# The attention mask of a windowed-attention stack: laid into PSUM by TensorE in bfloat16 instead of by ScalarE in float32

## What was changed

The mask is loaded as before, and VectorE makes one bfloat16 copy of it. In every step the scores now begin with two matmuls, one for each bank: the bfloat16 identity against the mask, repeated for four heads (256 columns), with `start=True`. The scores follow with `start=False` as before. ScalarE's mask copy and its semaphore are gone, and the scores wait for the copies of q and k in every step, not only in the first ones. The two matmuls that filled the banks once ahead of the loop are gone too. Apart from that, the layer-norm helper counts its steps on three semaphores where it had one, and can be called without a residual.

```diff
--- before.py
+++ after.py
@@ -853,17 +853,16 @@
                     sp.wait_ge(oa_st, 16 * B * 4 * 16)
 
 
-        def layer_norm(tag, residual, load=None, keep=None, store=None):
+        def layer_norm(tag, residual=None, load=None, keep=None, store=None):
             GT = 8
             with ExitStack() as st:
                 stats = sb(st, f"{tag}_stats", [P, 2, GT, 6])
                 mv = sb(st, f"{tag}_mv", [P, 2, GT, 2])
                 var = sb(st, f"{tag}_var", [P, 2, GT])
                 rstd = sb(st, f"{tag}_rstd", [P, 2, GT])
-
-                moments, var_ok, rstd_ok, normed = (
-                    sem(f"{tag}_{n}") for n in ("moments", "var_ok", "rstd_ok", "normed"))
-                STEPS = 2 * GT + 1
+                stats_ok, mv_ok, var_ok, rstd_ok, normed = (
+                    sem(f"{tag}_{n}") for n in ("stats_ok", "mv_ok", "var_ok", "rstd_ok", "normed"))
+                added = sem(f"{tag}_added") if residual is not None else None
                 kept = sem(f"{tag}_kept") if keep is not None else None
                 loaded = sem(f"{tag}_loaded") if load is not None else None
                 stored = sem(f"{tag}_stored") if store is not None else None
@@ -886,18 +885,19 @@
 
                         def statistics(n, u):
                             tiles = bass.ds(n * GT, GT)
-                            nc.vector.tensor_tensor(X[:, tiles, :], X[:, tiles, :], residual[:, tiles, :],
-                                                    ALU.add).then_inc(moments, 1)
-                            dve.wait_ge(moments, n * STEPS + 1)
+                            if residual is not None:
+                                nc.vector.tensor_tensor(X[:, tiles, :], X[:, tiles, :], residual[:, tiles, :],
+                                                        ALU.add).then_inc(added, 1)
+                                dve.wait_ge(added, n + 1)
+                                nc.vector.memset(pause[:, :], 0.0)
+                            for j in range(GT):
+                                nc.vector.bn_stats(stats[:, u, j, :], X[:, bass.ds(n * GT + j, 1), :]
+                                                   .rearrange("p a c -> p (a c)")).then_inc(stats_ok, 1)
+                            dve.wait_ge(stats_ok, (n + 1) * GT)
                             nc.vector.memset(pause[:, :], 0.0)
                             for j in range(GT):
-                                nc.vector.bn_stats(stats[:, u, j, :], X[:, bass.ds(n * GT + j, 1), :]
-                                                   .rearrange("p a c -> p (a c)")).then_inc(moments, 1)
-                            dve.wait_ge(moments, n * STEPS + GT + 1)
-                            nc.vector.memset(pause[:, :], 0.0)
-                            for j in range(GT):
-                                nc.vector.bn_aggr(mv[:, u, j, :], stats[:, u, j, :]).then_inc(moments, 1)
-                            dve.wait_ge(moments, (n + 1) * STEPS)
+                                nc.vector.bn_aggr(mv[:, u, j, :], stats[:, u, j, :]).then_inc(mv_ok, 1)
+                            dve.wait_ge(mv_ok, (n + 1) * GT)
                             nc.vector.tensor_scalar(var[:, u, :], mv[:, u, :, 1], EPS, None, ALU.add).then_inc(var_ok, 1)
 
                         def normalise(n, u):
@@ -950,7 +950,8 @@
             b1 = sb(st, "b_b1", [P, 6])
             lng, lnb = sb(st, "b_lng", [P, 1]), sb(st, "b_lnb", [P, 1])
             shift_in, shift_over = sb(st, "b_shift_in", [P, P]), sb(st, "b_shift_over", [P, P])
-            masks = sb(st, "b_masks", [P, LT, 2 * WIN])
+            masks0 = sb(st, "b_masks0", [P, LT, 2 * WIN])
+            masks_bf = sb(st, "b_masks_bf", [P, LT, 2 * WIN], BF16)
             sq = sb(st, "b_sq", [P, 2 * 8 * BD])
             ss = sb(st, "b_ss", [P, 2, 16])
             rnorm = sb(st, "b_rnorm", [P, 2, 16])
@@ -999,7 +1000,6 @@
             shift_done = sem("b_shift_done")
             shifted, xn_turned, h_full, y_full = sem("b_shifted"), sem("b_xn_turned"), sem("b_h_full"), sem("b_y_full")
             gel_done, hid_done = sem("b_gel_done"), sem("b_hid_done")
-            masked = sem("b_masked")
 
             wqkv_d, wo_d = T["L0_ffn_Wqkv"], T["L0_ffn_Wo"]
             N_WA, N_LN, N_W1, N_W2 = 3, 2, 5, 3
@@ -1033,8 +1033,8 @@
                         sp.dma_start(t[:, :, :, :].rearrange("p t a d -> p (t a d)"), T[name]).then_inc(c_ld, 16)
                     sp.dma_start(shift_in[:, :], T["shift_in"]).then_inc(c_ld, 16)
                     sp.dma_start(shift_over[:, :], T["shift_over"]).then_inc(c_ld, 16)
-                    sp.dma_start(masks[:, 0, :], T["window_first"]).then_inc(c_ld, 16)
-                    sp.dma_start(masks[:, 1, :], T["window"]).then_inc(c_ld, 16)
+                    sp.dma_start(masks0[:, 0, :], T["window_first"]).then_inc(c_ld, 16)
+                    sp.dma_start(masks0[:, 1, :], T["window"]).then_inc(c_ld, 16)
                     sp.wait_ge(c_ld, 96)
 
                 @block.gpsimd
@@ -1051,6 +1051,8 @@
                 def _(dve):
 
                     nc.vector.memset(xT_parts[64:128, :, 0:1].bitcast(F32), 0.0)
+                    dve.wait_ge(c_ld, 96)
+                    nc.vector.tensor_copy(masks_bf[:, :, :], masks0[:, :, :])
 
 
 
@@ -1343,23 +1345,20 @@
                             pe.wait_ge(k_out, m + 1)
                         pe.wait_ge(exp_done, m)
                         for p in range(4):
-                            if p == 3 and keys:
-
-                                pe.wait_ge(masked, m + 1)
                             last = nc.tensor.transpose(bank_b[:, p * P:(p + 1) * P],
                                                        pr[:, s % 2, p, :, :].rearrange("p a j -> p (a j)"),
                                                        ident[:, :])
                         last.then_inc(p_full, 1)
 
-                    def scores(s, m, behind):
+                    def scores(s, m):
 
                         t = s % 2
-
-
-                        if not behind:
-                            pe.wait_ge(q_out, m)
-                            pe.wait_ge(k_out, m)
-                            pe.wait_ge(masked, m)
+                        pe.wait_ge(q_out, m)
+                        pe.wait_ge(k_out, m)
+                        for j in range(2):
+                            nc.tensor.matmul(bank[3 + j][:, 0:8 * WIN].rearrange("p (h j) -> p h j", h=4),
+                                             ident_bf[:, :], masks_bf[:, t:t + 1, :].broadcast_to((P, 4, 2 * WIN)),
+                                             start=True, stop=False, skip_group_check=True)
                         for p in range(4):
                             for c in range(QB):
                                 for j in range(2):
@@ -1476,7 +1475,7 @@
                             if ok(j + 1):
                                 turn_probs(j + 1, m + 1, ok(j + 2))
                             if ok(j + 2):
-                                scores(j + 2, m + 2, ok(j) and ok(j + 1))
+                                scores(j + 2, m + 2)
                             if j % SEQ == SEQ - 1 and x_follows:
 
                                 pe.wait_ge(t_done, m + 4)
@@ -1499,10 +1498,6 @@
 
                         return (b - 1) % B if isinstance(b, int) else b - 1
 
-
-                    for j in range(2):
-                        nc.tensor.matmul(bank[3 + j][:, 0:8 * WIN].rearrange("p (a c) -> p a c", a=2), ident_bf[:, :],
-                                         ident_bf[:, None, :].broadcast_to((P, 2, P)), start=True, stop=True)
                     one_pass("first", 0, 0, ffn=False, output=False, new_layer=0)
                     one_pass("loop", 0, 0, ffn=False, output=False, new_wo=0)
                     one_pass("loop", 0, 1, output=False, new_ffn=0)
@@ -1579,12 +1574,6 @@
                         p2 = pr[:, s % 2, :, :, :].rearrange("p a j k -> p (a j k)")
                         nc.scalar.activation(p2, p2, ACT.Exp).then_inc(exp_done, 1)
 
-                    def mask(s):
-
-                        nc.scalar.copy(scored.rearrange("p a (h j) -> p a h j", h=4),
-                                       masks[:, s % 2, None, None, :].broadcast_to((P, 2, 4, 2 * WIN))
-                                       ).then_inc(masked, 1)
-
                     def scale_x(f):
                         act.wait_ge(shift_done, f + 1)
                         for t in range(LT):
@@ -1612,8 +1601,6 @@
                                 turned_x(0)
                             if ok(j + 1):
                                 exps(j + 1, m + 1)
-                            if ok(j + 2):
-                                mask(j + 2)
                             if ok(j + 4):
                                 squares(m + 4, before=ok(j + 3))
                             if ok(j + 2):
@@ -1641,7 +1628,6 @@
                             if last_front and j % 2:
                                 high_parts(l + 1, j // 2)
 
```

(2 more changed lines are left out.)

## What the kernel has to compute

```python
def local_attention(q, k, v):
    b, h, n, d = q.shape
    w = WINDOW                                  # 32
    nw = n // w
    bq = q.reshape(b, h, nw, w, d)
    bk = k.reshape(b, h, nw, w, d)
    bv = v.reshape(b, h, nw, w, d)
    bk2, bv2 = (look(bk), look(bv))             # the window before, and the own one
    ...
    mask = (it < jb) | (it > jb + w) | (jb == -1)
    sim = jnp.einsum('bhwie,bhwje->bhwij', bq, bk2) * QK_SCALE
    sim = jnp.where(mask, -jnp.finfo(sim.dtype).max, sim)
    attn = jax.nn.softmax(sim, -1)
    out = jnp.einsum('bhwij,bhwje->bhwie', attn, bv2)
    return out.reshape(b, h, n, d)

for i in range(DEPTH):                          # 6
    x = attn_layer(shift_tokens(x), Wqkv[i], q_scale[i], k_scale[i], Wo[i]) + x
    x = ffn_layer(shift_tokens(x), ln_g[i], ln_b[i], W1[i], b1[i], W2[i], b2[i]) + x
```

## Where the time went without the edit

| what | value |
|---|---|
| time, median of 3 runs | 5477.01 us (5475.16 to 5482.77) |
| the profiled execution: time / span | 5477.01 us / 5474.6 us |
| granted TensorE clock, mean | 0.962 of full speed |
| PE (TensorE matmuls) | 4925.6 us busy, 90% |
| PEld (TensorE weight loads) | 4118.6 us, 75% |
| DVE (VectorE) | 3974.1 us, 73% |
| POOL (GpSimd) | 3425.1 us, 63% |
| ACT (ScalarE) | 3233.6 us, 59% |

### One profiled run, no edit

How to read it: one execution, slowest core, us unless ns; L and a number is a source line. 1 busy time by engine, 2 the same in 40 slices (tenths; PEclk the granted TensorE clock), 3 DMA queues, 4 the chain that set the end, 5 groups by cost and what they waited for, 6 DMA issues and landing times. The chain is left out here.

```text
span 5474.6 us, 208441 instructions
## 1 busy us (share of the span) xinstructions
PE 4925.6 (90%) x85938; PEld 4118.6 (75%) x85938; DVE 3974.1 (73%) x7727; ACT 3233.6 (59%) x6019; POOL 3425.1 (63%) x2161
## 2 busy tenths in 40 slices
PE   5999999994999999999999999999999998588879
PEld 3888888883788788878887888788878887355557
DVE  3666666674888888888888888888888886554443
ACT  1333333332777777777777777777777775465654
POOL 1111111113999999999999999999999996221211
PEclk9999999997999999999999999999999999798888
DMA  1000000001322232223222322232222221000000
GB/s 42 6 4 6 5 5 6 6 4 51 79 62 63 65 82 63 64 63 82 64 63 64 84 64 63 63 84 63 64 62 73 64 63 43 4 0 0 0 5 16
DMA packets 365272, 241.44 MB, mean 44 GB/s; under 512 B 147278, under 2 KB 360924, under 8 KB 364012
## 3 DMA queue, kind: packets, MB, share of 16 engines
q1 hardware_dynamic: 362428, 232.91, 17.4%
q10 hardware_dynamic: 2480, 3.02, 0.2%
HBM read 24.58 MB, written 4.21 MB: 5 GB/s over the span
## 5 line engine op out<-in xcount | busy, mean ns | idle before, releaser
L1189 POOL TENSOR_TENSOR b_rnorm<-b_ss,neghalf 128x16 f32<-128x16 f32 x384 | 1118.4, 2913 | 55.6 <-DVE b_ss L1699 44.8
L1185 POOL TENSOR_TENSOR b_rot<-b_t 128x1024 f32<-128x1024 f32 x384 | 907.7, 2364 | 101.6 <-DVE b_t L1688 96.4
L1686 DVE TENSOR_TENSOR b_t<-psum,b_cosg 128x1024 f32<-128x1024 f32 x384 | 470.3, 1225 | 462.5 <-ACT b_sq L1557 456.6
L1194 POOL TENSOR_TENSOR b_qk<-b_rot,b_rnorm 128x1024 f32<-128x1024 f32 x384 | 731.8, 1906 | 57.9 <-POOL b_rnorm L1189 6.4
L365 POOL TENSOR_TENSOR a_k_diag<-a_k_parts,a_head_rows 128x1024 fp32r<-128x1024 f32 x64 | 119.9, 1896 | 749.5 <-PE psum L502 678.9
L1557 ACT ACTIVATE b_sq<-psum 128x1024 f32<-128x1024 f32 x384 | 393.3, 1024 | 330.2 <-PE psum L1305 329.9
L1300 PE MATMUL psum<-b_w_hi,b_xT_parts 128*128 128x512 f32 x1152 | 523.7, 455 | 27.4 <-issue 20.1
L1693 DVE TENSOR_REDUCE b_ss<-b_sq 128x16 f32<-128x1024 f32 x384 | 463.9, 1208 | 0.0
L1305 PE MATMUL psum<-b_w_hi,b_xT_parts 128*128 128x512 f32 x1152 | 457.8, 397 | 0.0
L1301 PE MATMUL psum<-b_w_lo,b_xT_parts 128*128 128x512 f32 x1152 | 456.2, 396 | 0.0
L651 ACT ACTIVATE a_probs<-psum,a_nbias 128x256 f32<-128x256 f32 x512 | 195.8, 489 | 395.5 <-DVE a_nbias L723 395.5
(11 more groups left out here) (248 smaller groups left out, 12380.4 us busy)
## 6 DMA issues: line engine op xcount, KB each, us to landing
b_v_win<-b_v SPq DMA_DIRECT2D x2304, 65.0 KB, 2.1
b_v_win<-b_v SPq DMA_DIRECT2D x1152, 32.5 KB, 1.9
oa<-XR SPq DMA_DIRECT2D x1024, 2.0 KB
xcur<-X SPq DMA_DIRECT2D x112, 128.0 KB, 2.0
b_wqkv<-in_L_ffn_Wqkv_dram SPq DMA_DIRECT2D x6, 1536.0 KB, 6.6
b_wo<-in_L_ffn_Wo_dram SPq DMA_DIRECT2D x12, 256.0 KB, 2.9
out_dram<-X SPq DMA_DIRECT2D x8, 256.0 KB, 2.3
b_w<-in_L_ffn_W_dram SPq DMA_DIRECT2D x6, 341.0 KB
```

The lines of the kernel that those rows point to most:

```text
L1185: nc.gpsimd.tensor_tensor(rot[:, i, :, :], t1[:, i, :, :], t2[:, i, :, :], ALU.add).then_inc(rot_done, 1)
L1189: nc.gpsimd.tensor_tensor(rnorm[:, i, :], ss[:, i, :], neghalf[:, :], ALU.pow).then_inc(rn_done, 1)
L1194: nc.gpsimd.tensor_tensor(qk[:, i, :, :], rot[:, i, :, :], rnorm[:, i, :, None].broadcast_to((P, 16, BD)), ALU.mult).then_inc(qk_done, 1)
L1686: nc.vector.tensor_tensor(t14, x4, tab(cosg, slice(0, BD), BD), ALU.mult)
```

## A guess before measuring

The prediction took TensorE to set the pace in the stack. The added matmuls' +104 us less 47 us given back in gelu waits made +57 us, so 5534 us, range 5480 to 5595 us.

## Timing with the edit

The edit cost 0.91% of the run time.

The changed kernel takes 5527.24 us (median of 4 runs, 5525.65 to 5533.41), against 5476.27 us before (median of 4, measured beside it): a ratio of 1.0091, 95% interval [1.0077, 1.0106]. It is slower by some 50 us. The forecast was 5534 us, with 5480 to 5595 us as its range.

What follows compares the result with a forecast made beforehand.

Steps and rivals of the forecast that it cites:

- TensorE is the bound of the stack: In the stack TensorE sets the pace; ScalarE idles 318.8 us before the squares, so most of its 220.2 us copies become idle.
- The price of the pair: Two mask matmuls ahead of the scores, 0.115 us each, lengthen each of 384 steps by 0.27 us, +104 us.
- the 0.04 us added for filling and waits: Part of the 0.27 us a step: 0.04 us for filling and the extra waits, beside 0.23 us for the two matmuls.
- What is given back: In one step of four TensorE's gelu wait absorbs the matmuls and ScalarE comes earlier: about 0.5 us a sequence, 47 us.
- The sum: Whole kernel: +104 us for the pair against 47 us given back, +57 us; slower 0.84.
- The copy of the mask made once, and the layer norm's semaphores: The single bfloat16 mask copy and the layer norm's semaphores, which change nothing in its order, are counted as zero.
- The strongest case for a faster kernel: ScalarE's lateness reaches more steps: 69.8 us and some 45 us saved, pair costs 77 us; about 5440 us, faster 0.08.

## Review

### Why the prediction was right, and where its terms were off

The kernel became slower by about 50 us (5476.27 to 5527.24 us, ratio 1.0091, interval 1.0077 to 1.0106) where 57 us was forecast. **The main cause is the time of two more matmuls in each of 384 steps on TensorE, which already set the length of a step.** With the pair added and a copy of the same size kept on ScalarE, the kernel took 5535.55 us, 60.8 us more than before; with the pair issued twice and no copy it took 5576.80 us, 50 to 56 us more than the changed kernel.

- **TensorE is the bound of the stack: right.** The copy that left ScalarE was 220.2 us busy; 176 us of it turned up as idle time ahead of the squares of q and k (318.8 to 495.0 us). With the copy removed and nothing put in its place (the mask is left out) the kernel took 5460.55 us, only 10 to 14 us less than before.

- **The price of the pair, forecast as 0.27 us a step, 104 us in all: the size was too high.** It is 0.22 us (transposes to scores 0.53 us before, 0.75 us after), 84.5 us in 384 steps. The two matmuls were nearly rightly sized from the projections, 0.115 us each against 0.11 us measured; of the 0.04 us added for filling and waits, for which the prediction had no row, nothing is seen. The 0.09 us that the 64x32 scores start later behind the transposes was there before (0.53 against 0.44 us to another group of full-size matmuls), and it moved behind the pair instead of being paid twice. Leaving the two added semaphore waits out changed nothing that can be told (5519.99 us, ratio 1.0089).

- **What is given back, forecast as 0.5 us in each sequence, 47 us in all: the size was too high, in ScalarE's part of it.** In the turns with a gelu, one in four, TensorE waits for ScalarE between the scores and the feed-forward matmuls that need the gelu, and the whole 0.22 us of the pair falls into this wait: with the pair added and a copy kept, the distance from the scores to these matmuls is 1.37 us in the median where it was 1.58 us, so 96 turns give 21 us. That the pair is absorbed there was right. The rest, 0.5 us less its own price of 0.27 us for the pair, 0.23 us a sequence, was to come from ScalarE being earlier. It came to 0.1 us (1.58 to 1.49 us with the copy alone taken away, and 1.37 to 1.27 us when it is taken away beside the pair): in these turns ScalarE without its copy waits for TensorE's projections before it can square, so 0.11 of the 0.58 us moved the squares, and the chain from them to the gelu has no idle time of its own. The total given back is 1.58 - 1.27 = 0.31 us in 96 turns, 30 us, not 47 us. (The idle time ahead of these matmuls fell by 35 us, 69.8 to 34.7; 5 us of that became longer distances inside the scores and are not won.)

- **The sum.** 84.5 - 30 = 54 us from the distances; 50 us by the ratio, 51 us by the medians. The forecast (104 - 47 = 57 us) came near it because both terms were too high by nearly 20 us in opposite directions: the direction was reasoned, the nearness of the number is in part luck.

- **The copy of the mask made once, and the layer norm's semaphores, counted as zero.** The layer norm in front of the stack and the loads behind it run from 1292.4 us to the first mask load at 1329.3 us before, 36.9 us, and from 1281.1 to 1317.7 us after, 36.6 us. The bfloat16 copy is one instruction of 1.16 us, run once. From the start of the last feed-forward matmul of W1 to the end of the kernel it is 827 us before and 824 us after, the helper's second use among it. So both profiles agree with zero to some us; no run tried these parts alone.

- **The strongest case for a faster kernel, about 5440 us, held to be unlikely (0.08): it was not borne out.** It asked that ScalarE's lateness reach TensorE in more steps than the gelu's. It doesn't: even with no pair at all, removing the copy gives 5460.55 us.

What stays open: in the two profiles the stack itself is 63 us longer, where distances and medians say 50 to 54 us. Of the rest 4 us are single pauses of TensorE of 1.8 to 3.0 us for which the profile shows no cause: 7.7 us in three of them after, 3.9 us in two before. With the two added semaphore waits left out the stack was 49 us longer than before in its profile, with the same distances in a step. The whole runs of one kernel differ by 8 to 22 us from the lowest to the highest, so I take the rest for such scatter, which no run here explains.

### What to carry to other kernels

Work moved from an engine with idle time to the one that sets the pace costs its length in every turn in which that engine doesn't wait, however small: two matmuls of 0.11 us in each of 384 steps lost 61 us, while the 0.58 us copy that they replaced was worth 10 to 14 us. To price a removal, find the first wait behind the removed instruction on its own engine: where the engine waits there for the pacing engine, only the part by which it was late is won. To price an addition on the pacing engine, count the distance between starts, and give back only the turns in which that engine already waits for something that the addition doesn't delay.

### What the runs showed of the hardware that I had not expected

- A group of 64x32 matmuls starts 0.09 us later behind full-size ones than another full-size group does (0.53 against 0.44 us behind four transposes; 0.31 us behind two matmuls that cost 0.22 us). It is paid once at the change, and it is the same behind the float32 transposes and behind the bfloat16 matmuls. No run shows why.
- Changing from float32 transposes to bfloat16 matmuls with another stationary matrix costs nothing that is seen: transposes to the pair 0.44 us, as transposes to transposes.
- ScalarE's switch between exponential and gelu is a table load of 1.28 us, once each way in every sequence, and one of the two is a quarter of the 4.7 us chain that TensorE waits for. The Trainium skill, ScalarE: Activation LUTs, section What ACT_TABLE_LOAD costs, gives 1283 ns for it, and the trace agrees to the nanosecond. No run here shows what the kernel would take without the switch.
